# A grouped 3x3 convolution as column-tiled matmuls on rows gathered by DMA, in a four-layer NCHW kernel

### What does this kernel compute?

```python
# layer 2: out channel n takes a 3x3 kernel on the input groups of its own parity, a 1x1 on the others
is3 = (group(in) - n) % 2 == 0          # 8 groups of 8 input channels
x = x + conv3x3(norm(x), W3 * is3) + conv1x1(norm(x), W1 * (1 - is3)) + b.sum(1)
# layer 3: q, k, v are 1x1 convolutions with batch norm; attention in 4 areas of 64 tokens, 8 heads of 8;
# a 5x5 depthwise convolution of v is added, then a 1x1 projection
x = x + bn(proj(attention(q, k, v) + bn(depthwise5x5(v))))
```

### Which lines change?

Layer 2's convolution is done differently. Channels are reordered on the host (`BY_GROUP` puts the input groups of one parity side by side, `BY_OUT` the output channels of one parity), so that each 32-partition stretch of the output has one dense weight. After norm 2 of a group, 16 DMAs for that group, eight issued by SP and eight by ACT, copy stretches of `xn_pad` (32 partitions, 1260 floats in one run, 158 KB) into `het_in`: three row shifts of the stretch of same parity and one of the other. One matmul 128x128 carries `X` itself into the bank in the new order, and then 3x4 matmuls of 128x32 weights follow, by column shift `dx` and output stretch `q`. ACT evacuates the bank with the bias (`het_out`) instead of DVE. In the list, `norm 2,1` moves ahead of `het 0,0`. The first q, k and v go into three banks, and the first keys are scaled, shifted and masked by DVE straight from PSUM (`first_keys`). The last norm's means go into bank `M`. POOL's clearing of `va` waits for norm 2 of group 1. The masking of weights on DVE is gone, replaced by two 128x4 products.

```diff
+SPAN_X = (NG - 1) * ROWS_X + W * (W + 2)
-          ("W3", 9 * 128), ("Wc", 128),
+          ("hetW", 2 * 3 * 32),
...
-SCHEDULE += [("het", 0, 0), ("norm", 2, 1), ("het", 1, 0), ("norm", 3, 0), ("het", 0, 1), ("start3",), ("het", 1, 1)]
+SCHEDULE += [("norm", 2, 1), ("het", 0, 0), ("het", 1, 0), ("norm", 3, 0), ("het", 0, 1), ("start3",), ("het", 1, 1)]
...
+        def rows_from(g, q):
+            same, cross = (64 * (q // 2) + 32 * s for s in (q % 2, 1 - q % 2))
+            return [(c, (NG * g) * ROWS_X + dy * (W + 2)) for c, dy in ((same, 0), (same, 1), (same, 2), (cross, 1))]
...
-            def group_means(l, g):
+            def group_means(l, g, kind="small"):
...
-            def het(jj, g):
+            def het(jj, g, kind="bulk"):
                 j = 2 * g + jj
-                pe.wait_ge(hetw_ready, 1)
-                pe.wait_ge(xn_ready[g], 2 * NG + 2 * jj + 2)
-                n = claim(pe, ("het", j), x_ready[2], 2 * j + 2)
-                for tap in range(9):
-                    dy, dx = tap // 3, tap % 3
-                    last = mm(bank(n), W3[:, tap, :], xn_pad[:, 2 * j:2 * j + 2, dy:dy + W, dx:dx + W],
-                              start=(tap == 0), stop=(tap == 8))
+                n = claim(pe, ("het", j), x_ready[2], 2 * j + 2, kind)
+                mm(bank(n), cst("to_by_out"), X[:, 2 * j:2 * j + 2, :].rearrange("p t n -> p (t n)"), start=True, stop=False)
+                pe.wait_ge(rows_ready[g], 16 * 16)
+                rows = het_in[g].rearrange("p q (t y x) -> p q t y x", t=NG, y=W + 2)
+                for dx in range(3):
+                    for q in range(4):
+                        last = mm(bank(n)[32 * q:32 * q + 32, :], hetW[:, q % 2, dx, :],
+                                  rows[:, q, 2 * jj:2 * jj + 2, 0:W, dx:dx + W], start=False, stop=(dx == 2),
+                                  tile_position=(0, 32 * q))
                 last.then_inc(het_mm, 1)
...
-                for which in "vkq":
-                    block3_in(0, which)
+                for which, kind in (("k", "M"), ("v", "o"), ("q", "pos")):
+                    block3_in(0, which, kind)
...
                 if w == 1:
-                    group_means(3, 1)
+                    group_means(3, 1, "M")
...
-                step(v.tensor_tensor(W3, W3, cst("het").unsqueeze(1).broadcast_to([P, 9, 128]), ALU.mult))
...
-                    v.scalar_tensor_tensor(out=X[:, t, :], in0=bank(n, q * HW, (q + 1) * HW), scalar=hb_sum,
-                                           in1=X[:, t, :], op0=ALU.add, op1=ALU.add).then_inc(x_ready[2], 1)
...
+            def first_keys():
+                dve.wait_ge(kms_ready, 2)
+                dve.wait_ge(k3_mm, 1)
+                for h in range(HG):
+                    v.tensor_scalar(km[:, 0, :, h, :], bank(where[("k3", 0)]).rearrange("p (t m) -> p t m", t=8),
+                                    km_s[:, h:h + 1], km_t[:, h:h + 1], ALU.mult, ALU.add).then_inc(km_ready, 1)
...
+            def het_out(jj, g):
+                j = 2 * g + jj
+                act.wait_ge(bias_ready, 2)
+                act.wait_ge(het_mm, j + 1)
+                for q in range(2):
+                    a.activation(X[:, 2 * j + q, :], bank(where[("het", j)], q * HW, (q + 1) * HW), ACT.Identity, bias=hb_sum)\
+                        .then_inc(x_ready[2], 1)
...
             def start3():
                 block3_v(0)
-                block3_k(0)
                 block3_q(0)
-                for h in range(HG):
-                    masked_keys(0, h)
+            def rows_of_groups(g, blocks):
+                act.wait_ge(xn_ready[g], 3 * NG)
+                for q in blocks:
+                    for s, (c, at) in enumerate(rows_from(g, q)):
+                        act.dma_start(het_in[g][32 * s:32 * s + 32, q, 0:SPAN_X], xn_flat[c:c + 32, at:at + SPAN_X])\
+                            .then_inc(rows_ready[g], 16)
+            def second_blocks(l, g):
+                if l == 2:
+                    rows_of_groups(g, (2, 3))
...
-            pool.wait_ge(x_ready[1], NP)
+            pool.wait_ge(xn_ready[1], 3 * NG)
             g_.memset(va.rearrange("p t b h e -> p (t b h e)"), 0.0).then_inc(zero3_ready, 1)
...
+            rows_of_groups(0, (0, 1))
+            rows_of_groups(1, (0, 1))
             sp.wait_ge(x_ready[1], NP)
             shifted_values(0)
```

More of the change, by code:

```diff
@@ L613, in _, with block3_in @@
             claimed.update(S=0, T=0, M=0, pos=0, o=0)
-            def block3_in(j, which):
+            def block3_in(j, which, kind="M"):
                 pe.wait_ge(xn_ready[j // 2], 3 * NG + 2 * (j % 2) + 2)
                 key, w, mm_sem, ready, v = {"q": ("q3", "qW", q3_mm, q3_ready, j + 1),
-                                            "k": ("k3", "kW", k3_mm, k3_ready, j + 1),
+                                            "k": ("k3", "kW", k3_mm, k3_ready, j),
                                             "v": ("v3", "vW", v3_mm, v3_ready, j + 1)}[which]
-                n = claim(pe, (key, j), ready, v, "M")
+                if which == "k" and j == 0:
+                    ready, v = km_ready, HG
+                n = claim(pe, (key, j), ready, v, kind)
                 mm(bank(n), wt(w), xn3[:, 2 * j:2 * j + 2, :].rearrange("p t n -> p (t n)"), start=True, stop=True)\
@@ L1075, in het @@
                 j = 2 * g + jj
-                dve.wait_ge(het_mm, j + 1)
-                n = where[("het", j)]
-                for q in range(2):
-                    t = 2 * j + q
-                    v.scalar_tensor_tensor(out=X[:, t, :], in0=bank(n, q * HW, (q + 1) * HW), scalar=hb_sum,
-                                           in1=X[:, t, :], op0=ALU.add, op1=ALU.add).then_inc(x_ready[2], 1)
                 for t in (2 * j, 2 * j + 1):
@@ L1163, in _ @@
                      "conv7": mean4, "add": add0, "in1": in1, "levels": levels1, "scores1": scores1, "mix": mix1,
-                     "out1": out1, "het": het}
+                     "out1": out1, "het": het, "start3": first_keys}
             for name, *at in SCHEDULE:
@@ L1502, in _, with rows_of_groups @@
             sp.dma_start(weight[:, cut:weight_n], weight_in[:, cut:weight_n]).then_inc(w_late, 16)
+            def rows_of_groups(g, blocks):
+                sp.wait_ge(xn_ready[g], 3 * NG)
+                for q in blocks:
+                    for s, (c, at) in enumerate(rows_from(g, q)):
+                        sp.dma_start(het_in[g][32 * s:32 * s + 32, q, 0:SPAN_X], xn_flat[c:c + 32, at:at + SPAN_X])\
+                            .then_inc(rows_ready[g], 16)
             def shifted_values(j):
@@ L1568, in chunks @@
         return m.reshape(NK, P, -1).transpose(1, 0, 2).reshape(P, -1)
-    het = ((i[:, None] % C) // (C // 8) - i[None] % C) % 2 == 0
+    by_group, by_out = (C * (i // C) + np.asarray(order)[i % C] for order in (BY_GROUP, BY_OUT))
+    paired = (by_out[:, None] // 2 == by_out[None] // 2) * 0.5
     spread = np.zeros((GB, NG, P))
@@ L1611, in layout, with het_rows @@
     k7 = k7.reshape(2, NK, P, HW).transpose(2, 1, 0, 3).reshape(P, -1)
-    w3 = i["L2_conv_W3"]
+    def het_rows(p):
+        outs = np.arange(p, C, 2)
+        same, cross = (np.asarray(BY_GROUP)[32 * s:32 * s + 32] for s in (p, 1 - p))
+        rows = np.zeros((4, 32, 3, 32), np.float32)
+        rows[:3] = i["L2_conv_W3"][outs][:, same].transpose(2, 1, 3, 0)
+        rows[3, :, 1] = i["L2_conv_W1"][outs][:, cross].T
+        return rows.reshape(P, 3 * 32)
     weight = pack(WEIGHT, {
@@ L1646 @@
     from concourse.bass_utils import run_bass_kernel_spmd
-    i = {k: np.asarray(a) for k, a in inputs.items()}
+    i = in_order({k: np.asarray(a) for k, a in inputs.items()})
     const = constants()
@@ L1658 @@
     r = run_bass_kernel_spmd(nc, [arrays], core_ids=[0])
-    return r.results[0]["out"]
+    return r.results[0]["out"].take(np.argsort(BY_OUT), 1)
```

52 lines of the change are left out of this document (35 added, 17 removed).

### What does the profiler show before the change?

One profiled execution on the slowest core, in us unless ns is written; L12 is line 12 of the kernel. 1 busy time (PEld: TensorE's weight loads), 2 busy tenths in 40 slices (PEclk: granted clock), 3 DMA queues, 4 the chain that ended last, 5 costly groups with the idle time before them and its releaser, 6 DMA issues.

```text
span 322.2 us, 5436 instructions
## 1 busy us (share of the span) xinstructions
PE 253.4 (79%) x2000; PEld 154.5 (48%) x2000; DVE 199.9 (62%) x539; ACT 130.8 (41%) x319; POOL 35.8 (11%) x64
## 2 busy tenths in 40 slices
PE   0578986661998699978389797864998998997963
PEld 0365643231565568978244342342455554564541
DVE  2763535357297974979872821175548868968862
ACT  1026588000345688857100004142547645733510
POOL 2650000001001000000101521009202002000000
PEclk9977999655699999979769988997599999999995
DMA  7900000000000000000000002315004304300001
GB/s 232 431 2 3 0 3 0 2 0 0 0 0 3 0 0 2 1 2 0 1 2 0 0 0 71 92 42 123 2 2 94 74 1 112 89 18 19 0 31 36
DMA packets 8106, 12.00 MB, mean 37 GB/s; under 512 B 1424, under 2 KB 7696, under 8 KB 7824
## 3 DMA queue, kind: packets, MB, share of 16 engines
q1 hardware_dynamic: 8080, 11.66, 12.3%
HBM read 5.36 MB, written 1.05 MB: 20 GB/s over the span
## 4 chain that ended last, share of the span: by engine, by line
PE 56%; DVE 27%; issue 6%; ACT 4%; POOL 4%; DMA 1%; SPq 0%; DVEq 0%; POOLq 0%; ACTq 0%
PE psum L606 9%; PE psum L641 6%; PE psum L500 4%; PE psum L669 4%; PE psum L687 4%; PE psum L659 3%; PE psum L621 3%; DVE smax L1121 3%; DVE xn_pad L1115 3%; POOL small L1426 2%; PE psum L461 2%; PE psum L546 2%; PE psum L396 2%; DVE xn_pad L802 2%; DVE region L802 2%
## 5 line engine op out<-in xcount | busy, mean ns | idle before, releaser
L606 PE MATMUL psum<-xn_pad,weight 128*128 128x512 f32 x72 | 35.9, 658 | 0.0
L1370 ACT ACTIVATE region<-psum 128x512 f32<-128x512 f32 x32 | 19.0, 593 | 30.1 <-PE psum L669 30.0
L1364 ACT ACTIVATE region<-region 128x512 f32<-128x512 f32 x32 | 20.1, 628 | 24.0 <-DVE region L1128 24.0
L1426 POOL TENSOR_TENSOR small<-small 128x4 f32<-128x4 f32 x8 | 8.1, 1018 | 186.2 <-DVE small L786 186.2
L1121 DVE TENSOR_REDUCE smax<-psum 128x8 f32<-128x512 f32 x32 | 21.9, 684 | 10.7 <-PE psum L659 10.7
L641 PE MATMUL psum<-region,w 128*32 128x512 f32 x160 | 22.5, 633 | 4.8 <-DVE region L1096 4.8
L606 PEld LDWEIGHTS psum<-xn_pad,weight 128*128 128x128 f32 x72 | 15.2, 214 | 19.1 <-issue 19.0
L669 PEld LDWEIGHTS psum<-const,region 128*128 128x128 f32 x128 | 14.4, 146 | 18.4 <-issue 13.1
L1128 DVE TENSOR_TENSOR region<-psum,smax 128x512 f32<-128x512 f32 x32 | 22.0, 688 | 0.6
L669 PE MATMUL psum<-const,region 128*128 128x128 f32 x128 | 21.5, 292 | 1.1 <-ACT region L1370 1.0
L687 PE MATMUL psum<-region 128*64 128x18 f32 x512 | 21.3, 217 | 0.0
(11 more groups left out here) (169 smaller groups left out, 493.3 us busy)
## 6 DMA issues: line engine op xcount, KB each, us to landing
region<-v_pad SPq DMA_DIRECT2D x64, 80.0 KB, 2.1
weight<-weight_in SPq DMA_DIRECT2D x1, 1920.0 KB, 12.5
const<-const_in SPq DMA_DIRECT2D x1, 1266.0 KB, 8.4
X<-x SPq DMA_DIRECT2D x4, 256.0 KB, 4.5
out<-xn_pad SPq DMA_DIRECT2D x8, 128.0 KB, 2.0
weight<-weight_in SPq DMA_DIRECT2D x1, 918.0 KB, 5.4
const<-const_in SPq DMA_DIRECT2D x1, 64.0 KB, 3.1
param<-param_in SPq DMA_DIRECT2D x1, 43.0 KB, 2.5
```

The lines of the kernel that those rows point to most:

```text
L606: last = mm(bank(n), W3[:, tap, :], xn_pad[:, 2 * j:2 * j + 2, dy:dy + W, dx:dx + W], start=(tap == 0), stop=(tap == 8))
L1364: a.activation(e3[:, u % NE, :], s_sub[:, u % NE, :], ACT.Exp, scale=HD ** -0.5).then_inc(e3_ready, 1)
```

### How long did it take before?

| what | before |
|---|---|
| median of 3 runs | 319.89 us (319.77 to 322.1) |
| profiled execution | 324.0 us, of it 322.2 us from first to last instruction (the span) |
| mean granted TensorE clock | 0.887 of full |
| PE busy / DVE / ACT / POOL | 253.4 / 199.9 / 130.8 / 35.8 us |
| instructions | 5436 |

### Did it help?

Change in run time: -3.2%.

The changed kernel takes 310.81 us (median of 4, 309.51 to 313.17), the kernel before 321.0 (4 runs: the three shown before and one more, of 323.98); the ratio is 0.968, 95% interval 0.958 to 0.977. Timed again in the last experiment, beside eleven runs of the kernel before (median 321.76), it was 0.961 (0.955 to 0.967). Ratios leave out runs over 1.5% above the fastest of their kernel as slow ones: in that last experiment three of the changed kernel's six, its profiled one among them, and two of the eleven before. The profiled execution was 310.58 us with a span of 308.0, against 324.0 and 322.2 before. So the two profiles stand 14.2 us apart in span, and the medians 10.2. Where the other 4 us went is part of what follows.

A forecast was written before the change was run, and what follows sets the result against it. The convolution's matmuls were the largest chain line, 9% of the span, with PE busy through layer 2. Layer 3's scores 14.0 us earlier, less 0.5 for bank `M`, gave -13.5: 310.5 profiled, 306.4 us median, range 300.5 to 313.5.

The forecast's parts named there:

- S: Start of layer 3's first scores; forecast at 195.6 instead of 209.6 us, 14.0 earlier.
- R: Reference mark from the experiments: end of norm 2's four applies for group 0, 160.2 us in the changed kernel's profile.
- rival (4): Layer 3 gives part back: bank `M` late by 2 and position copies late by 2, 310 us; chance 8%.
- Gather, group 0: Copies of group 0's rows into `het_in`: ready at 170.5 us, between 168.0 at best and 173.7 at worst.
- Rival (3): Gather runs at 237 GB/s: rows at 173.7 instead of 170.5, +3.2 on everything after, 309.6 us; chance 22%.
- Norm 2 of group 1: Moved ahead in layer 2: applies done at 170.8 instead of 182.2, its 16 copies ready about 180.5 us.
- Convolution: Layer 2's tiled matmuls: 4.1 us per `j` instead of 8.0, 15.6 off PE, plus 1.7 after an idle stretch.
- Rival (1): Tiled convolution sets don't lift PE's clock: 7.6 us per `j`, S at 208.1, 318.9 us; chance 8%.
- Layer 3's start: k, v, q in three banks take 2.7 us, `first_keys` 2.7 hidden under `het 1,1`, scores at 195.6.
- Bank `M`: Layer 3's second k waits for the last norm's coefficients; bounds +2 and -3 us, taken as +0.5.
- The 310.6: Port-rule estimate for the gather: a group takes 11.9 us, rows come 4.2 later than taken, time 310.6.
- I carry the difference over: Last step: profiled 324.0 stood 4.1 above median 319.9, so forecast 310.5 profiled and 306.4 us median.

The follow-up runs named there:

- the last experiment: Changed kernel, unedited, timed again beside the spread kernel and the kernel before; changed kernel's median 311.05 us over six runs, ratio 0.961.
- the half copies: Against the changed kernel, each gather copy cut in two, with a semaphore per `j`, first halves issued first; 311.1 us (4 runs).
- the wide copies: Against the changed kernel, four 128-partition copies fill each group without the regrouping, so the reference isn't computed; 303.6 us (1 run).
- SP alone: Against the changed kernel, SP issues all 16 copies of a group and ACT none; 310.1 us (1 run).
- the order back: Against the changed kernel, norm 2 of group 1 goes back behind the first convolution block; 322.3 us (1 run).
- second profile: Profiled execution of the unedited changed kernel, run again beside the spread kernel; median of those six runs 311.05 us.
- the run with the order alone: Kernel before, old convolution, with only norm 2 of group 1 moved ahead and POOL's clearing after its applies; 319.6 us (1 run).
- the spread kernel: Changed kernel with copies cut in two, group 1's shared between SP and ACT around ACT's evacuations, ACT's stretch order turned; 305.85 us, ratio 0.952.
- early clearing: Against the changed kernel, POOL's clearing runs beside norm 2's applies of group 1, as before the change; 314.9 us (1 run).

### Why was the prediction right, and where it was off?

The time, 310.8, lies in the range (300.5 to 313.5), on the side that was forecast, 4.4 us above the 306.4. The mechanism held: the convolution fell off the path and S came 11.8 us earlier by R, where 14.0 were forecast. (The upper bound is summed a little high: 309.6 and the 3.6 of rival (4) give 313.2.) By its steps, in S and R:

- *Gather, group 0*: mis-sized. I took rows at R + 9.9, with R + 13.1 as the worst; they came at R + 14.1, and those of group 1 at R + 26.7 instead of 19.9. "The rows are long like the loads', the stretches narrow like the copies': I take the middle" was the wrong weighing: the length showed no effect (the half copies' rows of 2448 B moved at about the rate of the 5040 B), the narrow stretches went with a factor of two (the wide copies). For group 1 "queue behind nothing" was wrong too: its copies were issued from R + 10.3, and those of group 0 held the engines until R + 14. Rival (3)'s rate was what happened, and a little less than it. The Trainium skill's port rule ("SBUF — State Buffer", "Door 1: The DMA port swizzle") has about 218 GB/s for copies that reach one half of the ports; the trace has 207 to 224, which agrees, and the rows came 4.2 us later than I took them, which is the estimate made from that page. That one half of the ports is the reason is not shown: with the writes parted over both halves the rate was 237 to 272, not double. Its sentence on the issuers ("DMA: Bandwidth & Descriptors", "Issuing engines are not separate DMA queues") agrees with SP alone (14.3 against 14.1); with half copies issue time did bind (127 to 130 GB/s from one issuer).
- *Norm 2 of group 1*: applies done at R + 10.3, taken as 10.2. Right, and that it was needed is shown (49.4 with the order back).
- *Convolution*: 4.1 us a `j` taken; 1.06 + 2.78 = 3.8 measured, since sets that follow each other take 2.78 / 3 = 0.93 and not 1.07. Rival (1) falls: the clock rose within the first block, 4.25 us.
- *Evacuation*: 1.9 taken, 182.3 to 184.05 is 1.8. That ACT's issues would be over before it was right, by 2 us: the halves show what it costs when they aren't.
- *Layer 3's start*: 2.7 taken for k, v, q, 2.84 measured; `first_keys` 2.95 against 2.7, over at 194.0, hidden. S at R + 35.0 taken, at R + 37.2 measured: 2.2 late where the rows were 4.2 and 6.8 late, because group 1's rows had 3 us of cover in my sum, the sets were faster, and the third block ran at full clock (2.78), where I had charged 1.7 us for a low one. That last was luck: in the second profile the same block took 4.48 and S came at R + 38.8.
- *Copies for the position convolution*: no wait. They were needed later than I had it, since the k's wait pushed the first set to S + 12.1.
- *Bank `M`*: the k at S + 9.9, taken as 9.8; the second scores 0.9 later. Layer 3 in this profile came out 2.0 shorter than in the profile before, inside my bounds. But it is 2.3 longer than the 108.3 of the same code as before in the run with the order alone, of which 0.9 is already there at the second scores. So against a kernel before that passes this place at full clock, layer 3 gives something back, as rival (4) has it.

In spans the sum held: 322.2 - 13.5 = 308.7 was forecast and 308.0 measured. That it came so near is luck: S stood at 197.4 instead of 195.6, 1.8 late, and layer 3 took 110.6 us instead of 113.1, 2.5 short, and the two cancel but for 0.7. The 310.6 that the prediction names beside the port rule comes as near to the 310.8 in the same way: its rows were right, but of their 4.2 us only 2.2 reached S. The step that failed in the time is the last: "I carry the difference over". The profiled execution before stood 4.1 us above the median of the three runs (3.0 above that of four), and I subtracted the whole gain from the median, as if both had the same excess. They hadn't. The runs of the kernel before, by span and mean granted clock, lie for the most part at 317.7 to 318.7 us with 0.901 to 0.902, 319.3 to 320.1 with 0.896 and 321.4 to 322.3 with 0.887; the profiled one was of the last kind. The changed kernel's profile (310.58) stood at its median (310.81). Ten microseconds at half clock sat in layer 3 of the profile before; the run with the order alone passed the same place at full clock and was 4.4 us faster there. That this is where the kernel before varies from run to run is argued from that one profile and the clocks, not shown. So part of the 14.2 us between the profiles was, by this argument, never in the kernel, and the rows that I had put forward as a chance of gain ("where now it is at 0.51") were the sign of it.

### What carries over to other kernels?

Before trusting a difference of profiles, compare the profile's time with the median, and look for stretches at half clock: if the one is high and the other there, the profile may hold time that the typical run has not, and a gain measured against it can be too large. A gather through DMA should be priced by the rate of copies as narrow as its own, here half of what copies of 128 partitions moved. It puts the norm before it onto the path, so start it first. Cutting it so that the first consumer can begin early paid only once the issues were shared out too. Before giving an engine DMAs to issue, list what stands behind them in its queue.

### What did the runs show of the hardware that was not expected?

- Copies between SBUF stretches of 32 partitions kept the DMA engines at a share of 1.0 with 207 to 224 GB/s; 128-partition copies with the same 5040 B rows moved 406 to 428 at the same share. The copies with 1280 B rows, 123 GB/s at a share of 0.52, would be 237 at full share, an estimate from these two numbers: four times the row length brought nothing. Two queues that wrote to different halves of the partitions moved 237 to 272.
- One kernel, unedited, ran from 306.8 to 312.1 us in six runs, with spans from 304.1 at a mean clock of 0.903 to 309.4 at 0.871: the same block of 24 records took 2.78, 4.25 or 5.35 us, by whether PE's clock was at its low or its high level (1.2 and 2.4 GHz) in it. The wait just before a block doesn't tell its clock: the third block took 2.78 us after a wait of 1.52, 4.48 after none (second profile, and the spread kernel), and 5.35 after 3.20 (early clearing). So a difference of one or two us between single profiles can be clock alone.
- Four 128x32 float32 matmuls of 512 columns side by side take 0.93 us at full clock when sets follow each other, and between them and full-width matmuls the timeline has no gap (the `X` matmul runs from 178.45 to 179.58, the sets start at 179.51).
